# Attention scores with the small operand stationary in two column tiles, in a fused cross-attention and ternary FFN

## What was changed

The scores are formed transposed: the centred context `ccT` (64 columns) is stationary and the 512 columns of x stream. Even k go to the upper 64 rows of the bank, odd k to the lower 64, as two column tiles. ScalarE copies the bank to SBUF (`half`), and four products with `fold`, two identities of 64 one above the other, add the two halves and turn the scores back to rows of x. The fold stands on TensorE between blocks 2 and 3 of slot j = 0; the copy stands on ScalarE ahead of `x_square` and `quantize_3`.

```diff
@@ sync @@
             def load_xT(a):
                 if later(a):
-                    sp.wait_ge(s_scores_ps, a)
+                    sp.wait_ge(s_half_ps, a)
@@ scalar @@
             def attention_ccT(a):
                 act.wait_ge(s_ccT_ps, a + 1)
                 if later(a):
-                    act.wait_ge(s_scores_ps, a)
+                    act.wait_ge(s_half_ps, a)
                 nc.scalar.copy(ccT[:, :, :].rearrange("p k m -> p (k m)"), CT[:, :]).then_inc(s_ccT_made, 1)
+
+            def attention_half(a):
+                act.wait_ge(s_half_ps, a + 1)
+                nc.scalar.copy(half[:, :], R[1][:, :]).then_inc(s_half_made, 1)
...
             attention_ccT(0)
+            attention_half(0)
...
                 if prep and j == 2:
                     two(x_sum, b + 2, 2)
+                if attn and j == 0:
+                    attention_half(b + 1)
                 if attn and j == 0 and not first:
                     two(x_square, b + 1, 2)
@@ vector, once @@
+            nc.vector.tensor_tensor(fold[:, :], identf[:, 0:M], identf[:, M:2 * M], ALU.add).then_inc(s_fold_made, 1)
@@ tensor @@
                 pe.wait_ge(s_xT_in, 16 * (a + 1))
+                for k in range(KD):
+                    side = k % 2 * M
+                    mm = nc.tensor.matmul(R[1][side:side + M, :], ccT[:, k, :], xTs[:, k, :, :].rearrange("p j q -> p (j q)"),
+                                          start=(k < 2), stop=(k >= KD - 2), tile_position=(0, side))
+                mm.then_inc(s_half_ps, 1)
+
+            def attention_fold(a):
+                pe.wait_ge(s_fold_made, 1)
+                pe.wait_ge(s_half_made, a + 1)
                 for j in range(TPB):
-                    for k in range(KD):
-                        mm = nc.tensor.matmul(R[1][:, j * M:(j + 1) * M], xTs[:, k, j, :], ccT[:, k, :],
-                                              start=(k == 0), stop=(k == KD - 1))
+                    mm = nc.tensor.matmul(R[1][:, j * M:(j + 1) * M], half[:, j * P:(j + 1) * P], fold[:, :],
+                                          start=True, stop=True)
                 mm.then_inc(s_scores_ps, 1)
...
             attention_scores(0)
+            attention_fold(0)
...
                 up(t, 2, q)
+                if attn and j == 0:
+                    attention_fold(a)
                 up(t, 3, q)
```

More of the change, by code:

```diff
@@ L105, in bit_ffn_xattn @@
         identf = sb("identf", [P, P])
+        fold = sb("fold", [P, M])
+        half = sb("half", [P, TPB * P])
         ident16 = sb("ident16", [P, P], F16)
@@ L215, in bit_ffn_xattn @@
         s_rs_made = sem("rs_made")
+        s_fold_made = sem("fold_made")
+        s_half_ps = sem("half_ps")
+        s_half_made = sem("half_made")
         s_scores_ps = sem("scores_ps")
```

## What the kernel has to compute

```
scores = layernorm(x) @ ctx.T / sqrt(D), masked;  x = x + softmax(scores) @ ctx
u = layernorm(x)
h = silu(bit(u, w1, g1)) * bit(u, w2, g2)
x = x + bit(h, w3, g3)
bit(a, w, g): rmsnorm(a) * g rounded to 8-bit steps per row, times w rounded to -1, 0, 1 (scaled)
```

## Baseline

| | |
|---|---|
| time, median of 3 | 475.66 us (475.59 to 479.4) |
| the profiled execution: its time, its span | 479.48 us, 477.7 us |
| TensorE (PE) busy | 416.1 us, 87% |
| VectorE (DVE) busy | 408.4 us, 85% |
| ScalarE (ACT) busy | 351.9 us, 74% |
| GpSimd (POOL) busy | 337.7 us, 71% |
| score products, all 8 batches, PE busy | 36.3 us |
| mean granted TensorE clock | 0.975 |

### Profiler output for the unedited kernel

One profiled execution on the slowest core, in us unless ns is written; L12 is line 12 of the kernel. 1 busy time (PEld: TensorE's weight loads), 2 busy tenths in 40 slices (PEclk: granted clock), 3 DMA queues, 4 the chain that ended last, 5 costly groups with the idle time before them and its releaser, 6 DMA issues. The chain is left out here.

```text
span 477.7 us, 8349 instructions
## 1 busy us (share of the span) xinstructions
PE 416.1 (87%) x1926; PEld 197.3 (41%) x1926; DVE 408.4 (85%) x917; ACT 351.9 (74%) x609; POOL 337.7 (71%) x535
## 2 busy tenths in 40 slices
PE   0633776799999999999999999999999999899995
PEld 0611532234644464446434543445444644334442
DVE  3496795979899999999999999999999999988662
ACT  1678669977698859886988788878886886656552
POOL 0156836887877887877877787778777878867650
PEclk9999996789999999999999999999999999989998
DMA  6997561444557454735674466446644444434421
GB/s 266 397 394 238 196 265 22 132 90 89 115 144 182 88 119 148 180 86 119 174 176 88 110 179 164 85 110 187 169 95 110 91 88 89 89 67 86 112 66 46
DMA packets 110504, 67.45 MB, mean 141 GB/s; under 512 B 100752, under 2 KB 100880, under 8 KB 106768
## 3 DMA queue, kind: packets, MB, share of 16 engines
q1 hardware_dynamic: 110480, 67.19, 53.2%
HBM read 34.14 MB, written 8.39 MB: 89 GB/s over the span
## 5 line engine op out<-in xcount | busy, mean ns | idle before, releaser
L492 POOL TENSOR_TENSOR stageB<-stageB,g3b 128x512 f32<-128x512 f32 x128 | 164.1, 1286 | 54.4 <-DVE stageB L865 53.7
L1096 PE MATMUL S<-W2q,q12T 128*128 128x512 f16 x512 | 136.9, 391 | 9.5 <-DVE stageB L865 6.3
L1096 PE MATMUL S<-W1q,q12T 128*128 128x512 f16 x512 | 136.9, 391 | 3.3 <-ACT sg L658 1.8
L658 ACT ACTIVATE sg<-S,asc 128x512 f32<-128x512 f32 x128 | 87.8, 686 | 58.2 <-PE S L1096 51.1
L1124 PE MATMUL DN<-W3q,stageB 128*128 128x512 f16 x512 | 121.1, 390 | 9.0 <-DMA stageB<-stageB 5.8
L865 DVE TENSOR_TENSOR stageB<-sg,S 128x512 f32<-128x512 f32 x128 | 86.9, 679 | 15.7 <-ACT sg L658 12.2
L871 DVE TENSOR_REDUCE hm<-stageB 128x1 f32<-128x512 f32 x128 | 86.5, 677 | 1.7 <-POOL stageB L492 1.7
L1096 PEld LDWEIGHTS S<-W2q,q12T 128*128 128x128 f16 x512 | 49.8, 100 | 77.6 <-DVE stageB L865 14.7
L1124 PEld LDWEIGHTS DN<-W3q,stageB 128*128 128x128 f16 x512 | 50.1, 100 | 73.3 <-issue 15.6
L1096 PEld LDWEIGHTS S<-W1q,q12T 128*128 128x128 f16 x512 | 49.9, 101 | 70.5 <-issue 11.1
L650 ACT ACTIVATE stageB<-stageB,hf 128x1024 f16<-128x1024 f32 x64 | 69.8, 1141 | 4.8 <-DVE hf L888 4.8
(11 more groups left out here) (100 smaller groups left out, 404.1 us busy)
## 6 DMA issues: line engine op xcount, KB each, us to landing
xTs<-in_xT SPq DMA_DIRECT2D x8, 1024.0 KB, 7.0
X<-in_x SPq DMA_DIRECT2D x8, 1024.0 KB, 5.9
out_x<-X SPq DMA_DIRECT2D x32, 256.0 KB, 3.0
X<-in_w1T SPq DMA_DIRECT2D x4, 1024.0 KB, 12.8
stageB<-in_w2T SPq DMA_DIRECT2D x4, 1024.0 KB, 20.9
X<-in_w3T SPq DMA_DIRECT2D x4, 1024.0 KB, 6.3
ctxr<-in_ctx SPq DMA_DIRECT2D x16, 128.0 KB, 3.0
ctxc<-in_ctx SPq DMA_DIRECT2D x8, 128.0 KB, 3.8
```

The lines of the kernel that those rows point to most:

```text
L492: nc.gpsimd.tensor_tensor(gh[q][:, part], hp[:, part], g3b[:, part], ALU.mult).then_inc(s_gh_made, 1)
L658: nc.scalar.activation(sg[n % 2][:, :], S1[n % 2][:, :], ACT.Silu, scale=asc[z][:, 0:1])\
L1096: mm = nc.tensor.matmul(bank[n % 2][:, :], q12T[q][:, i * KD + k, :], w[:, n, k, :], start=(k == 0), stop=(k == KD - 1))
```

## Timing with the edit

The edit cost 0.58% of the run time.

The changed kernel took 480.11 us (median of 20 runs) against 477.33 us of the kernel before in its 20 runs: ratio 1.0058, 95% interval 1.0041 to 1.0075. It is slower by 2.8 us, clear of the noise and well within 1%. The profiled execution took 478.9 us, with a span of 477.1 us at a mean granted clock of 0.943. Single profiled runs lie a little over 2 us off the medians here, so the traces are compared batch by batch and not by their spans.

The account below looks back on a forecast made before the run. The prediction took TensorE to bound the loop, VectorE close behind. TensorE's 0.5 us saving would be lost to ScalarE's lateness, net loss 0.4 us a batch: 475.7 + 3, about 478.5 us, range 471 to 485 us.

Parts of the forecast that it names:

- ScalarE would be late by 2.7 us, have 0.87 us of idle time to absorb it, and delay VectorE's gate: ScalarE waits some 2 us for the scores, then copies about 0.67 us; VectorE's gate starts 1.3 us late, near 179.8.
- The loop is bound by TensorE, with VectorE close behind: In the loop, one batch of 50.10 us has TensorE busy 48.97 us and VectorE 47.34 us.
- TensorE's saving, 0.5 us a batch, pays 3.5 us at most: Scores in the loop: 3.68 us of passes become 3.18 us (tiles 2.26, fold 0.92), seven times.
- Net 0.4 us a batch: In the loop, VectorE's lateness costs TensorE its saving and partly reappears one slot on: 7 x 0.4 = 3 us slower.
- The column tiles might not run side by side, 488 us: Scores would take 5.4 us instead of 3.68, seven times 1.7 us more; strongest way to over 1% slower (chance 0.35).

## Review

### Why the prediction was right in its time and wrong in its sum

The prediction gave 478.5 us, no change beyond 1%, range 471 to 485; the kernel took 480.11 us against 477.33. That is no change beyond 1%, and the loss of 2.8 us is the size it named (3 us, on a base of 475.7 us, the median of three runs, which is why its time lies 1.6 us low). The size came out by luck: one term that was counted does not exist in the loop, so the loss a batch was put too small, and a gain at the start that cancels the difference was left out.

**The main cause of the slowdown: ScalarE, strictly in order, waits 1.86 us for the new scores and copies them in 0.59 us ahead of the activation that feeds VectorE, and VectorE, which sets the pace of the loop, then stands idle for 1.04 us in each batch.** A batch takes 50.25 us in place of 49.48. With the copy moved behind two squares of x, and nothing else changed, a batch takes 49.45 us and the kernel 475.4 us. With the old scores kept and ScalarE alone kept busy for about 2.4 us at that place, VectorE waits 0.92 us and a batch takes 50.11 us.

- *ScalarE would be late by 2.7 us, have 0.87 us of idle time to absorb it, and delay VectorE's gate.* Right. Its quantizations begin 2.35 us later in the batch, and the activation behind them, which had followed after 0.87 us of idle time, follows at once. The gate was forecast 1.3 us late; counted from the start of the scores it is 1.02 us late, and the wait before it is 1.04 us. TensorE's wait of 0.65 us one slot on did grow, to 1.19 us.
- *The loop is bound by TensorE, with VectorE close behind.* Wrong, and this is the step that failed. It was read from busy times, 48.97 us against 47.34 us of 50.10. With the column tiles alone, without copy and fold, TensorE's scores took 1.65 us less a batch, and the batch still took 49.46 us. Within such a batch VectorE waited for no other engine. With two VectorE instructions of the softmax left out and the old scores, the batch fell to 48.69 us. TensorE's rows overlap: a block of four products has a row of 1.03 us and the next begins 0.86 us after it, so a wait shows as idle time only in part (1.1 us in a batch of the kernel before). Counted from start to start, the products of a batch need, by an estimate from the rows, about 4 x (6.9 + 3.45) us for the blocks and `down`, 3.5 us for the scores, and some 2.7 us for transposes and readout, 47.6 us of 49.48. So TensorE loses 1.9 us of a batch to waits before and, with 0.81 us less to do, 3.5 us after. VectorE has under 3 us of gaps in a batch of the kernel before, none longer than 0.22 us. The Trainium skill warns of reading TensorE so: Perfetto Trace Analysis, section Identifying the Most-Contended Engine, says that the busy share of the matmul row is not a good measure of how close TensorE is to its roofline. By that rule the 98% was no proof, and the runs agree. The reason that the page gives, that pipelined instructions look smaller in the trace, does not fit here: the rows look longer, 1.03 us against 0.86 us.
- *TensorE's saving, 0.5 us a batch, pays 3.5 us at most.* The size of the work was near: two pairs of tiles were put at 2.26 us and the fold at 0.92 us; they took 1.87 and 0.84, so the saving is 0.81 us. But in the loop it was worth 0.03 us a batch. Only with VectorE lighter by two instructions did the new scores bring 0.72 us.
- *Net 0.4 us a batch.* Mis-sized: 0.77 us a batch, since nothing stood against VectorE's wait. Over six batches that is 4.6 us. The sum had seven; the scores of the second batch are formed at the start.
- *The start of the kernel was not in the sum.* With the new scores in the first two batches alone, the kernel took 476.03 us against 478.4 of before, 1.3 to 4.1 us less by the interval. There the old scores took TensorE 7.09 us and ScalarE waited for it; from the scores to the last weight's sum the stretch shrank by 1.8 to 2.2 us. So the change is 4.6 us less 1.8 to 2.2 us, 2.4 to 2.8 us, against 2.8 us measured (2.0 to 3.6 us by the interval). Two misses of about 2 us each cancelled.
- *The column tiles might not run side by side, 488 us.* They do not cost that: the four products of 512 columns took 1.87 us, less than the readout's rows had suggested, and not 4.5 us. Their loads of the stationary operand come two at a time, one pair 0.43 us after the other:

```profile
170.72 0.14 PEld L1069 LDWEIGHTS R<-xTs,ccT 128*64 128x64 f32 x2 [0.29 <-issue]
171.15 0.14 PEld L1069 LDWEIGHTS R<-xTs,ccT 128*64 128x64 f32 x2 [0.29 <-issue]
```

The Trainium skill, TensorEngine Tiling (Array Packing), section Key Properties, says that different tiles can load and multiply in parallel, and that a change of tiling mode drains the array. The pairs agree with the first; no run here puts the tiles one after the other. As to the second, the tiled scores begin 0.95 us after the start of the block of products ahead (169.28 to 170.23 us), where untiled ones follow after 0.86 us (171.82 to 172.68 us), so such a change costs at most some 0.09 us here. The same page's section PSUM Bottleneck says that tiling speeds up TensorE but not the emptying of PSUM. Here TensorE's part fell from 3.52 to 1.87 us, and emptying the bank for it is a new copy of 0.59 us, the one that ScalarE waited for and did ahead of other work.

What stays open: the step from the seventh batch's scores to the eighth's takes between 49.6 and 51.1 us in the kernels with the full softmax (50.5 with the change, 49.7 before, 51.1 with the new scores at the start only), and no run isolates why. From the last weight's sum, at about 70 us, to the scores of the third batch the traces differ too, by up to 2.5 us (51.3 us before, 49.8 us with ScalarE held up, 52.3 us with the new scores at the start only), so that the gain at the start cannot be followed through single traces, and its effect on the whole time rests on the timed runs. That the kernel with the tiles alone ends 2 us below the one with the copy behind the squares, at the same time a batch, is not explained in full either; its start also lacks the copy and the fold.

### What to carry to other kernels

Before work is taken off an engine, look for the engine that hardly ever waits for another: here it was VectorE, busy 94% of a batch with one wait of 0.2 us for another engine, and not TensorE at 98%, whose rows overlap. A copy that hands a result over costs more by where it stands in an in-order engine than by its length; behind two squares that were ready, the same copy left the batch at 49.45 us, against 49.48 us of the kernel without it. And a saving that brings nothing can become real once the pacing engine is made lighter, so measure the two together before it is thrown away.

### What was not expected of the hardware

- Four fp32 products of 512 columns with 64 stationary columns, in two column tiles, hold TensorE for 1.87 us at a granted clock of 1.00, 0.47 us for each of the four; the sixteen products of 64 columns that do the same sums took 3.52 us, 0.22 us each.
- In the first two batches the old scores took 7.09 us against 3.68 us later, so the new ones save most there: their rows at 12 us of the traces are 3.68 us, and 1.08 us for the fold, 2.3 us less in all. ScalarE's copy and the waits around it take most of that back at this point: from the start of the scores to the softmax's transposes it is 9.48 us in place of 10.05 us.
